# Two attention blocks on eight cores: first loads of x and of layer 0's key and value weights in three DMAs with 4 KB rows instead of six with 2 KB rows

### What is the reference?

```python
# layer 0: group norm (32 groups), linear attention over 8 heads, projection, residual
xn = group_norm(x, gn_w, gn_b)
q, k, v = split(einsum('oc,bchw->bohw', qkv_w, xn))      # 8 heads of 32 channels
k = softmax(k, axis=pixels)
att = einsum('bhdn,bhen->bhde', k, v)
out = einsum('bhde,bhdn->bhen', att, q)
x = x + proj_w @ out + proj_b
# layer 1: group norm (8 groups), the same kind of attention, and a second group norm
xn = group_norm(x, gn1_w, gn1_b)
q, k, v = split(einsum('bchw,oc->bohw', xn, w_qkv))
q = softmax(q, axis=pixels);  k = softmax(k, axis=head channels)
ctx = einsum('bhdn,bhen->bhde', k, v)
out = w_out @ einsum('bhde,bhdn->bhen', ctx, q) + b_out
x = x + group_norm(out, gn2_w, gn2_b)
```

### What was edited?

x's first channel half, the whole key and value weights and x's second channel half are three loads in this order; each row, on the DRAM side and in SBUF, is 4 KB. All engines that waited for a chunk of x now wait for its whole half, and those that waited for a half of the weights wait for all of them. The loads behind them are unchanged.

```diff
-        x_loaded = [[sem(f"x_loaded{c}{j}") for j in range(NJ)] for c in range(CH)]
-        w0_loaded = [sem(f"w0_loaded{c}") for c in range(CH)]
+        x_loaded = [sem(f"x_loaded{c}") for c in range(CH)]
+        loaded = lambda c, j: x_loaded[c]
+        w0_loaded = sem("w0_loaded")
...
-            for c in range(CH):
-                for j in range(NJ):
-                    sp.dma_start(xs[:, c, chunk(j)], x[c, :, chunk(j)]).then_inc(x_loaded[c][j], 16)
-                sp.dma_start(w0[:, c, :], w0_kv[:, c, :]).then_inc(w0_loaded[c], 16)
+            sp.dma_start(xs[:, 0, :], x[0, :, :]).then_inc(x_loaded[0], 16)
+            sp.dma_start(w0[:, :, :], w0_kv).then_inc(w0_loaded, 16)
+            sp.dma_start(xs[:, 1, :], x[1, :, :]).then_inc(x_loaded[1], 16)
...
-                dve.wait_ge(x_loaded[c][j], 16)
+                dve.wait_ge(loaded(c, j), 16)
...
-            dve.wait_ge(w0_loaded[0], 16)
+            dve.wait_ge(w0_loaded, 16)
...
-                act.wait_ge(x_loaded[c][j], 16)
+                act.wait_ge(loaded(c, j), 16)
...
-                act.wait_ge(w0_loaded[c], 16)
+                act.wait_ge(w0_loaded, 16)
```

### Where does the old version spend its time?

The page is one execution under the profiler, slowest core; times in us unless marked ns, Lnnn a source line. Parts: engine busy times, 40 slices in busy tenths (PEclk is TensorE's granted clock), DMA queues, the critical chain, the costliest instruction groups (busy, mean ns, idle before and its releaser), DMA issues.

```text
span 74.6 us, 1647 instructions; the slowest of 8 cores (71.8 to 74.6 us)
## 1 busy us (share of the span) xinstructions
PE 63.0 (84%) x649; PEld 52.8 (71%) x649; DVE 46.7 (63%) x123; ACT 32.7 (44%) x64; POOL 29.2 (39%) x47
## 2 busy tenths in 40 slices
PE   0792789999999998999999999999999799996000
PEld 0780467898799985889788799899998365885000
DVE  0035699335993322475599439599899794498960
ACT  3423061040597902354156108059995722049610
POOL 6460206089200396000034220693978399203200
PEclk9999955999999999999999999999999999999955
DMA  0999899500000000000000000000000000000275
GB/s 5 280 209 186 167 284 351 209 0 0 0 9 0 0 9 0 0 0 9 4 0 0 0 0 0 0 0 0 0 0 9 4 0 9 0 0 0 86 280 197
DMA packets 2167, 4.30 MB, mean 58 GB/s; under 512 B 368, under 2 KB 368, under 8 KB 2160
## 3 DMA queue, kind: packets, MB, share of 16 engines
q1 hardware_dynamic: 1872, 3.93, 18.5%
q10 hardware_dynamic: 288, 0.27, 1.1%
HBM read 3.15 MB, written 1.05 MB: 56 GB/s over the span
## 4 chain that ended last, share of the span: by engine, by line
PE 72%; DVE 11%; DMA 7%; issue 2%; POOL 2%; DVEq 1%; ACT 1%; SPq 0%
PE psum L477 16%; PE psum L256 10%; PE psum L419 8%; PE psum L303 8%; DMA xs<-x 7%; PE psum L369 5%; PE psum L498 4%; DVE gn_raw L582 4%; PE psum L395 3%; PE psum L376 3%; PE psum L453 3%; PE psum L466 2%; PE psum L331 2%; DVE result L842 2%; PE psum L502 2%
## 5 line engine op out<-in xcount | busy, mean ns | idle before, releaser
L1022 POOL TENSOR_TENSOR gn_rstd<-gn_var,half_neg 128x1 f32<-128x1 f32 x6 | 3.3, 557 | 21.2 <-DVE gn_var L604 15.8
L477 PE MATMUL psum<-w_hi,yn_hi 128*128 128x256 f32 x32 | 9.4, 294 | 0.0
L477 PE MATMUL psum<-w_hi,yn_lo 128*128 128x256 f32 x32 | 9.0, 282 | 0.0
L477 PE MATMUL psum<-w_lo,yn_hi 128*128 128x256 f32 x32 | 9.0, 281 | 0.0
L1069 POOL TENSOR_SCALAR xs<-ys,out_base 128x512 f32<-128x512 f32 x4 | 6.8, 1698 | 3.1 <-issue 3.1
L582 DVE BATCH_NORM_STATS2 gn_raw<-xs 128x6 f32<-128x512 f32 x4 | 2.7, 688 | 5.8 <-DMA xs<-x 5.8
L477 PEld LDWEIGHTS psum<-w_hi,yn_hi 128*128 128x128 f32 x32 | 6.0, 188 | 0.2
L477 PEld LDWEIGHTS psum<-w_lo,yn_hi 128*128 128x128 f32 x32 | 6.1, 190 | 0.0
L1059 POOL TENSOR_TENSOR w_lo<-w,w_hi 128x768 fp32r<-128x768 f32 x2 | 3.6, 1816 | 6.3 <-ACT w_hi L902 6.3
L582 DVE BATCH_NORM_STATS2 gn_raw<-psum 128x6 f32<-128x512 f32 x7 | 4.9, 697 | 1.8 <-PE psum L419 1.0
L477 PEld LDWEIGHTS psum<-w_hi,yn_lo 128*128 128x128 f32 x32 | 6.0, 188 | 0.0
(11 more groups left out here) (157 smaller groups left out, 177.3 us busy)
## 6 DMA issues: line engine op xcount, KB each, us to landing
xs<-x SPq DMA_DIRECT2D x4, 256.0 KB, 5.4
w<-w_qkv SPq DMA_DIRECT2D x1, 768.0 KB, 9.3
out<-result SPq DMA_DIRECT2D x3, 256.0 KB, 2.1
w<-w_kv SPq DMA_DIRECT2D x2, 256.0 KB, 6.5
w0q<-w_q SPq DMA_DIRECT2D x1, 256.0 KB, 8.4
p<-w_proj SPq DMA_DIRECT2D x1, 256.0 KB, 8.1
wo<-w_out SPq DMA_DIRECT2D x1, 256.0 KB, 9.1
out<-result ACTq DMA_DIRECT2D x1, 256.0 KB, 2.1
```

The lines of the kernel that those rows point to most:

```text
L477: mm = pe.matmul(kv_bank(g, t), lhsT=y_part[:, c, tile(t)], rhs=w_part[:, c, g * KV:(g + 1) * KV], start=c == 0 and t % 2 == 0 and y_part ...
L1022: pool.tensor_tensor(gn_rstd[:, s, c:c + 1], gn_var[:, s, c:c + 1], half_neg[:, :], ALU.pow).then_inc(gn_rstd_ready[s][c], 1)
```

### How fast was the old version?

| | |
|---|---|
| time, median of 3 runs | 76.22 us (76.2 to 76.47) |
| profiled execution, its own time | 76.45 us |
| span of its slowest core (core 3) | 74.6 us |
| spans of the other cores | 71.8 to 74.2 us |
| mean granted TensorE clock, core 3 | 0.953 |
| busy on core 3: PE, DVE, ACT, POOL | 63.0, 46.7, 32.7, 29.2 us |
| chain of waits on core 3, share of the span | PE 72%, DVE 11%, DMA 7% |
| median from issue to landing: x chunk, key and value weights of a half | 5.4 us, 6.5 us |

### What was expected?

The prediction took the start to be bound by loads: statistics end 1.4 us earlier, waiting for the whole half costs up to 0.5 us and weights still bind somewhere, so 1.0 us gain was taken: 75.2 us, range 73.9 to 76.9 us.

### Did it help?

Change in run time: +1.9%.

The changed kernel takes 77.39 us (median of 4 runs, 77.21 to 77.54) where the kernel before, on the same chip, takes 76.21 us (75.97 to 76.47). The ratio is 1.0192, 95% interval 1.013 to 1.0254: slower by 1.2 us. The profiled execution took 77.54 us, and its slowest core has a span of 75.6 us.

The account below looks back on a forecast made before the run.

Parts of the forecast that it names:

- the landing time: Loads at the start: x's first half lands near 4.3 us at some 260 GB/s, all weights by 6.5 us.
- The price of the coarser wait: Statistics of x's first half: waiting for the whole half costs up to 0.5 us where the chunks came early.
- The strongest other side: Bytes set the DMA pace: core 0's weights land about 10.3 us, product 10.7 us, time 77.3 us; chance of slower 0.23.
- x's second half behind the whole weights: Loads: x's second half lands near 8.5 us, still ahead of its statistics, so nothing is given back.
- A shift of the product: TensorE chain from key product to key transposes, almost without a gap: an earlier product moves the end one for one.

### Why was the prediction wrong?

**The main cause.** x's first channel half is loaded as one and awaited as one, so everything that started on its first chunk now starts when all 512 KB are there, and on the slowest core they came at 6.88 us. With that part alone put back into two chunk loads with their own waits, and the two other large loads kept, the kernel took 76.56 us, 1.0019 times the kernel before (0.9937 to 1.0102). The interval leaves room for a small loss by the two other loads, but ends below that of the whole change. With that part alone applied to the kernel before it took 77.13 us (1.0022 to 1.0193 times). The whole change gave 77.39 us, 1.0192 times (1.013 to 1.0254).

**What it consists of.** First the wait. With two chunk loads, but one wait for both, the kernel took 77.14 us (1.0059 to 1.0186 times). The interval overlaps that of the run with chunk waits, so the times alone do not settle this part; the traces of those two runs put the key product (TensorE's first real matmuls) on the latest core at 10.21 us instead of 9.32 us, with x only 0.15 us later. Second the landing. As one load, the half landed at 4.1 to 4.3 us on one core of each pair and at 6.3 to 6.9 us on the other. The two chunk loads with one wait had it everywhere by 5.9 us. The ratios (1.0123 and 1.0192) have overlapping intervals, so the size of this second part is not settled. Nor is a single landing a constant of a kernel: with the loads of the kernel before left as they were, one traced execution had the whole half at up to 6.45 us and another by 5.2 us.

**The step that failed: the landing time.** The prediction read 187 GB/s with 2 KB rows and 352 GB/s with 6 KB rows, put 4 KB rows at 250 to 290 GB/s, and let x's first half land near 4.3 us, with no core excepted. Four cores did that. On core 5, the slowest, the rate was 303 GB/s from 2.5 to 3.5 us, then 133 GB/s for two microseconds, and the half landed at about 6.9 us. The latest second chunk before had 6.45 us. The rate fell at 3.5 us in the kernel before, too (80 to 221 GB/s for the next two microseconds on its eight cores); new was that by then the four late cores had moved only 347 to 356 KB and the four early ones 506 to 547 KB, where the kernel before had moved 459 to 514 KB on every core. (The same six loads had moved 347 to 444 KB by 3.5 us in an execution of another session, so part of this changes with the execution; no pair was split so widely there.) A rate of busy DMA engines in one stretch was carried over to another stretch, and the row length was taken for the reason of the difference. The early 285 GB/s with 2 KB rows stood beside it and spoke against that. Why the two cores of a pair get unequal amounts by 3.5 us stays open.

**An average rate is not a landing.** On core 5 of the changed kernel the DMA engines had moved about 850 KB from 1.5 to 6.5 us (53, 303, twice 133 and 230 GB/s), more than the 512 KB of x's half, when that half was still not complete (it landed at 6.88 us). Loads queued behind it had gone ahead in part. The Trainium skill, in "DMA: Bandwidth & Descriptors", section "Why a DMA increments its semaphore by 16 and not by 1", says that the parts of a DMA finish independently on up to 16 engines and only the full count means that all has landed. The 850 KB agree with it; no view here shows the 16 engines one by one.

**The price of the coarser wait was mis-sized.** It was put at up to 0.5 us, and only where the chunks came early. It holds on the late core too: the first chunk's statistics no longer run while the second chunk is on its way, so from the landing to the aggregate (VectorE's joining of the two statistics) 1.33 us pass instead of 0.72 us, 0.61 us more. On the latest cores of the two runs that differ in this wait alone, it put the product some 0.7 us further behind the landing. The prediction compared a landing at 4.3 us, both statistics behind it, with a landing at 6.45 us, and so hid this term behind the hoped-for landing.

**Not counted at all: what stands between the landing and the product.** TensorE's dummy matmuls read x's high part, so they too now wait for the whole half. On the late core TensorE stood idle for 2.76 us ahead of them, and the chain of waits runs through them: three, the group average, four more, and the product. The last four took 2.05 us where they had taken 1.17 us on the slowest core before, and ran on until 11.44 us, so that the product started 0.64 us instead of 0.40 us behind the scaled weights. This is no mark of the late cores: on seven of the eight cores of the changed kernel the product came 4.33 to 4.36 us after the landing; on the eighth, where the four took 1.17 us, it came after 3.99 us. That the idle time slowed them is not shown, as they took 2.05 us on core 0 of the kernel before as well, with no wait ahead of them.

The group average came another 0.22 us later. Of this 0.16 us is one VectorE operation that took 0.37 us instead of 0.21 us. GpSimd's operation for the low part ran beside it, until 8.87 us, and VectorE's ended at 8.89 us; on the slowest core before, GpSimd was done with it (at 5.59 us) long before.

The first part of the product gave back 0.66 us: on the slowest core before, the granted clock was 0.57 and 0.53 (nearer to the level of 1.2 GHz than to that of 2.4 GHz) from 9.3 to 13.1 us, after it was 1.00. No run tests what sets these two paces.

**The strongest other side had the right time and a wrong mechanism.** It gave 77.3 us, by weights that land at 10.3 us and hold up the product. The product was indeed held up, but by x: on the slowest core the product started at 11.24 us, and the scaled weights waited 0.67 us for the reciprocal root and not for a load. That there is still a way to lose by the weights was seen where they were held back until x's half had landed: 1.97 us of waiting for them on the slowest core and 78.48 us in all.

**What held.** TensorE carries the chain from the product on: on the slowest cores the rest of the span behind the second group average was 60.4 us before and 60.5 us after. A shift of the product did not move the end one for one, though: the product came 1.60 us later and the end 1.0 us, by the 0.66 us above. x's second half behind the whole weights held up no statistics; on none of the eight cores had they idle time before them.

### What carries over to other kernels?

Before two loads are merged, look at what starts on the first of them: here a statistic of 0.69 us and the matmuls that keep TensorE going started on the first chunk, and one larger load had to win that back first. Read the landing on the latest core and not an average rate, and do not scale a rate from a stretch where other loads were in flight. When a wait is added in an experiment, look at where the table load of ScalarE went: two waits in place of one moved its 1.28 us behind the data, the product came 5.53 us behind the landing instead of 4.35 us, and the time (77.17 us) looked just like the loss that was to be explained.

### What did the runs show of the hardware?

- The cores of a pair get their first load unequally. As one load of 512 KB with 4 KB rows, it landed at 4.11 us on core 4 and at 6.88 us on core 5, with the same issue time of 0.80 us, and in the traced execution each of the four pairs had one early and one late core. By 3.5 us the early cores had moved 506 to 547 KB and the late ones 347 to 356 KB; with six loads of 2 KB rows all eight had moved 459 to 514 KB in one traced execution and 347 to 444 KB in another. In the stretch from 2.5 to 3.5 us the two moved 383 and 303 GB/s, 686 GB/s in all. The Trainium skill, in "HBM Reference", section "Specifications (TRN2)", lets two cores share a domain of about 716 GB/s, and that stretch agrees. From 3.5 to 5.5 us the two had only 253 and 133 GB/s, 386 in all, so a full memory domain does not explain the slow stretch.
- The slow stretch is not one of long rows: from 3.5 to 5.5 us the kernel before moved 80 to 221 GB/s a core, and the kernel with two chunk loads and one wait 59 to 92 GB/s. How late the half lands goes with what is queued behind it. With the weights held back until the half had landed, all eight cores had it by 5.2 us. Whether it is the core's own later load or its neighbour's, and what stalls, stays open.
- The same 512 KB as two loads of 64 partitions with 4 KB rows landed late on every core (6.4 to 7.9 us), and from 3.5 to 4.5 us no core moved more than 49 GB/s, two of them nothing; as two loads of 128 partitions with 2 KB rows it landed by 5.9 us.
- On the slowest core of the changed kernel four dummy matmuls took 2.05 us with a granted clock of 1.00 in the rows, the pace that the kernel before shows at a granted clock near 0.57 (four matmuls of the product in 2.08 us). The granted clock alone did not tell the pace. Idle time ahead of them did not either: with no wait ahead of them four took 2.05 us on core 0 of the kernel before, and after a wait of 1.68 us four took 1.17 us on its core 3.
- In the statistics of x's first half a VectorE operation on 128x1 elements took 0.21 us alone, and 0.31 to 0.37 us where GpSimd's operation on 128x512 elements ran until its end: on all eight cores of the changed kernel, and on cores 0, 4, 5 and 7 of the kernel before.
